# Adjacent score blocks and adjacent value blocks on TensorE, with the loop orders of four engines rearranged

### What does this kernel compute?

```python
def attn_layer(x, Wqkv, qs, ksc, Wo):
    q, k, v = jnp.split(x @ Wqkv, 3, -1)            # 16 heads of 64
    q = l2norm(q) * qs
    k = l2norm(k) * ksc
    q = q * cos * scale + rotate_half(q) * sin * scale
    k = k * cos / scale + rotate_half(k) * sin / scale
    out = local_attention(q, k, v)                  # windows of 32, one back; softmax of 8 * q.k, masked
    return out @ Wo

def ffn_layer(x, g, bln, W1, b1, W2, b2):
    xn = (x - mu) / jnp.sqrt(var + 1e-05) * g + bln
    a, gate = jnp.split(xn @ W1 + b1, 2, -1)
    return a * jax.nn.gelu(gate, approximate=False) @ W2 + b2

for i in range(6):
    x = attn_layer(shift_tokens(x), ...) + x
    x = ffn_layer(shift_tokens(x), ...) + x
```

### What was edited?

No function is altered; only the order of the calls in the main loops. TensorE: the two score blocks stand side by side, as do the two transposes of p, the two value blocks and the two halves of the output projection; the feed-forward centring and variance come ahead of the scores, the gates ahead of the transposes of p, and the mask is written just ahead of the scores of its own tile. ScalarE: the explicit Gelu load ahead of the copy of block 0 of p is gone (all those calls now run before the first tile), and `ffn_gelu(g, 0)` stands between the copies of blocks 0 and 1 of p; the explicit Exp load stands between the two copies of v, from iteration 9 on only; both copies of v stand ahead of the exponential. VectorE and GpSimd are reordered as well.

```diff
@@ -437,23 +437,23 @@
                     tables(*SPLIT_STEP[g])
 
             for g in range(-4, G + 1):
-                if live(g + 4):
-                    table_half(g + 4)
-                if live(g + 1):
-                    add_halves(g + 1, 0, 1)
+                if live(g):
+                    add_halves(g, 1, 1)
+                    unit(g, 0)
+                    unit(g, 1)
+                if live(g + 1):
+                    add_halves(g + 1, 0, 0)
+                if live(g + 2):
+                    table_half(g + 2)
                 if live(g - 1):
                     ffn_inv_deviation(g - 1)
                     ffn_diagonal(g - 1)
                 if live(g + 1):
                     fold_squares(g + 1)
+                    add_halves(g + 1, 0, 1)
                     add_halves(g + 1, 1, 0)
-                    add_halves(g + 1, 1, 1)
-                    unit(g + 1, 0)
-                    unit(g + 1, 1)
                 if live(g + 4):
                     weights(g + 4)
-                if live(g + 2):
-                    add_halves(g + 2, 0, 0)
 
         @block.scalar
         def _(act):
@@ -602,53 +602,54 @@
                     weights_high(*SPLIT_STEP[g])
 
             act.wait_ge(in_prm, 16)
-            for g in range(-5, G):
-                if live(g):
-                    ffn_scale(g)
-                if live(g + 2):
-                    square(g + 2, 3)
-                    evac_v(g + 2, 0)
+            for g in range(-22, G + 9):
                 if live(g + 1):
                     probabilities(g + 1)
-                if live(g):
-                    load_table(ACT.Gelu, g)
-                if live(g + 1):
                     evac_p(g + 1, 0)
                 if live(g):
                     ffn_gelu(g, 0)
-                if live(g + 2):
-                    evac_v(g + 2, 1)
+                if live(g + 1):
+                    evac_p(g + 1, 1)
                 if live(g):
                     ffn_gelu(g, 1)
                     ffn_gelu(g, 2)
                 if live(g + 1):
-                    evac_p(g + 1, 1)
-                if live(g + 5):
-                    weights(g + 5)
-                if live(g + 1):
                     evac_o(g + 1, 0)
+                    evac_o(g + 1, 1)
                 if live(g + 2):
                     carry_k(g + 2)
-                if live(g):
-                    load_table(ACT.Exp, g)
                 if live(g + 3):
                     square(g + 3, 0)
-                if live(g + 1):
-                    evac_o(g + 1, 1)
+                if live(g + 2):
+                    evac_q(g + 2, 0)
                 if live(g + 3):
                     square(g + 3, 1)
                 if live(g + 2):
-                    evac_q(g + 2, 0)
                     evac_q(g + 2, 1)
+                if live(g + 1):
+                    ffn_square(g + 1)
+                    ffn_scale(g + 1)
+                if live(g + 2):
+                    evac_k(g + 2, 0, 0)
                 if live(g + 3):
                     square(g + 3, 2)
                 if live(g + 2):
-                    evac_k(g + 2, 0, 0)
                     evac_k(g + 2, 0, 1)
+                if live(g + 3):
+                    square(g + 3, 3)
+                if live(g + 2):
                     evac_k(g + 2, 1, 0)
                     evac_k(g + 2, 1, 1)
-                if live(g + 1):
-                    ffn_square(g + 1)
+                if live(g + 6):
+                    weights(g + 6)
+                if live(g + 22):
+                    load_table(ACT.Gelu, g + 22)
+                if live(g + 3):
+                    evac_v(g + 3, 0)
+                if live(g - 9):
+                    load_table(ACT.Exp, g - 9)
+                if live(g + 3):
+                    evac_v(g + 3, 1)
 
         @block.tensor
         def _(pe):
@@ -983,53 +984,50 @@
             pe.wait_ge(masks_ready, 3)
             pe.wait_ge(cleared, 7)
             for g in range(-3, G):
-                if live(g + 2):
-                    project(g + 2, 1)
-                if live(g + 1):
-                    transpose_q(g + 1, 0)
+                if live(g + 1):
                     transpose_q(g + 1, 1)
+                if live(g):
+                    ffn_centre(g)
+                if live(g + 1):
+                    transpose_k(g + 1, 0)
                 if live(g + 2):
                     project(g + 2, 2)
                 if live(g + 1):
-                    transpose_k(g + 1, 0)
                     transpose_k(g + 1, 1)
-                if live(g):
-                    project_o(g, 1)
-                if live(g + 1):
-                    scores(g + 1, 0)
-                if live(g):
-                    ffn_centre(g)
-                if live(g + 1):
-                    scores(g + 1, 1)
+                if live(g + 2):
+                    project(g + 2, 3)
+                if live(g + 1):
+                    mask_scores(g + 1)
                 if live(g):
                     ffn_variance(g)
+                if live(g + 1):
+                    scores(g + 1, 0)
+                    scores(g + 1, 1)
                 if live(g + 2):
-                    project(g + 2, 3)
                     project(g + 2, 4)
+                    project(g + 2, 5)
                 if live(g):
                     ffn_spread(g)
-                if live(g + 2):
-                    project(g + 2, 5)
-                if live(g + 1):
-                    transpose_p(g + 1, 0)
-                if live(g):
                     ffn_gates(g, 1)
                     ffn_gates(g, 0)
                 if live(g + 1):
+                    transpose_p(g + 1, 0)
+                    transpose_p(g + 1, 1)
                     values(g + 1, 0)
-                    transpose_p(g + 1, 1)
-                if live(g + 2):
-                    mask_scores(g + 2)
+                    values(g + 1, 1)
+                    transpose_o(g + 1, 0)
                 if live(g):
                     ffn_out(g)
                 if live(g + 1):
-                    transpose_o(g + 1, 0)
-                    values(g + 1, 1)
+                    transpose_o(g + 1, 1)
                     project_o(g + 1, 0)
+                    project_o(g + 1, 1)
                 if live(g + 3):
                     project(g + 3, 0)
-                if live(g + 1):
-                    transpose_o(g + 1, 1)
+                if live(g + 2):
+                    transpose_q(g + 2, 0)
+                if live(g + 3):
+                    project(g + 3, 1)
             for j in range(OUT_TILES):
                 back(j)
 
@@ -1363,61 +1361,58 @@
                 v.tensor_tensor(yout[:, j, :], yout[:, j, :], x1[:, t, :], ALU.add).then_inc(y_ready, 1)
 
             for g in range(-2, G + 1):
-                if live(g):
-                    row_sums(g)
-                if live(g + 1):
-                    square_sums(g + 1)
+                if live(g + 1):
+                    inv_norms(g + 1, 0)
+                    inv_norms(g + 1, 1)
                 if live(g - 1):
                     ffn_gated(g - 1, 0)
                 if live(g + 1):
-                    guard_sums(g + 1)
+                    inv_norms(g + 1, 2)
                 if live(g):
                     inv_sums(g)
+                if live(g + 1):
+                    inv_norms(g + 1, 3)
+                if live(g):
+                    output(g, 0)
                 if live(g - 1):
                     ffn_gated(g - 1, 1)
                 if live(g + 1):
-                    inv_norms(g + 1, 0)
+                    inv_norms(g + 1, 4)
                 if live(g - 1):
                     ffn_gated(g - 1, 2)
-                if live(g + 1):
-                    inv_norms(g + 1, 1)
                 if live(g):
-                    output(g, 0)
-                if live(g + 1):
-                    inv_norms(g + 1, 2)
-                    inv_norms(g + 1, 3)
+                    output(g, 1)
+                if live(g + 1):
+                    inv_norms(g + 1, 5)
+                    inv_norms(g + 1, 6)
+                    inv_norms(g + 1, 7)
                 if live(g - 1):
                     ffn_add_x(g - 1)
-                if live(g + 1):
-                    inv_norms(g + 1, 4)
-                    inv_norms(g + 1, 5)
                 if live(g + 2):
                     round_x(g + 2)
-                if live(g + 1):
-                    inv_norms(g + 1, 6)
-                if live(g + 2):
                     rest_of_x(g + 2)
-                if live(g + 1):
-                    inv_norms(g + 1, 7)
                 if live(g):
-                    output(g, 1)
+                    add_x(g)
                 if live(g + 2):
                     rotate(g + 2, 0)
                     rotate(g + 2, 1)
                     rotate(g + 2, 2)
                 if live(g):
-                    add_x(g)
+                    ffn_variances(g)
+                if live(g + 2):
```

(31 more changed lines are left out.)

### What did one profiled run look like?

The page is one execution under the profiler, slowest core; times in us unless marked ns, Lnnn a source line. Parts: engine busy times, 40 slices in busy tenths (PEclk is TensorE's granted clock), DMA queues, the critical chain, the costliest instruction groups (busy, mean ns, idle before and its releaser), DMA issues.

```text
span 483.7 us, 12068 instructions; the slowest of 8 cores (480.7 to 483.7 us)
## 1 busy us (share of the span) xinstructions
PE 420.7 (87%) x4579; PEld 334.6 (69%) x4599; DVE 361.4 (75%) x799; ACT 332.9 (69%) x598; POOL 325.2 (67%) x241
## 2 busy tenths in 40 slices
PE   3768387999999998999979989899899999999675
PEld 2535265787787786877757768777677787787564
DVE  4797765758888788788777887888878878878332
ACT  3551044368887797797867977889778788887652
POOL 6277247386966868869668697696796876756200
PEclk9967576899999999999999999999999999999995
DMA  6862614141552544534618436175263542251300
GB/s 171 227 205 79 203 43 89 44 89 54 122 135 86 131 128 138 132 89 101 160 47 203 128 106 136 50 215 140 81 131 91 150 115 78 56 131 47 86 1 16
DMA packets 24775, 53.66 MB, mean 111 GB/s; under 512 B 2800, under 2 KB 7024, under 8 KB 24720
## 3 DMA queue, kind: packets, MB, share of 16 engines
q1 hardware_dynamic: 24720, 52.91, 41.6%
HBM read 42.08 MB, written 10.81 MB: 109 GB/s over the span
## 4 chain that ended last, share of the span: by engine, by line
PE 52%; POOL 21%; issue 12%; DVE 8%; ACT 5%; DMA 1%; SPq 0%; POOLq 0%; DVEq 0%
PE ps L818 11%; PE ps L811 10%; POOL u L376 7%; PE ps L906 6%; PE ps L864 6%; PE ps L926 6%; POOL u L389 5%; PE ps L965 4%; POOL sq L382 3%; PE ps L974 2%; ACT pr L571 2%; POOL tabl L367 2%; POOL frs L394 1%; POOL fdiag L399 1%; DMA tr<-in_x 1%
## 5 line engine op out<-in xcount | busy, mean ns | idle before, releaser
L1248 DVE TENSOR_TENSOR tr<-ps,tabl 128x1024 f32<-128x1024 f32 x80 | 96.2, 1222 | 40.5 <-ACT sq L541 40.5
L389 POOL TENSOR_TENSOR u<-u,rn 128x1024 f32<-128x1024 f32 x40 | 75.4, 1906 | 73.6 <-DVE rn L1055 73.6
L376 POOL TENSOR_TENSOR u<-tr 128x512 f32<-128x512 f32 x80 | 101.1, 1281 | 11.4 <-DVE tr L1248 11.4
L541 ACT ACTIVATE sq<-ps 128x512 f32<-128x512 f32 x80 | 47.9, 599 | 53.4 <-PE ps L811 51.3
L811 PE MATMUL ps<-whi,xs 128*128 128x512 f32 x240 | 77.2, 404 | 0.0
L811 PE MATMUL ps<-wlo,xs 128*128 128x512 f32 x120 | 57.1, 476 | 5.6 <-DVE xs L1235 2.5
L567 ACT ACT_TABLE_LOAD x40 | 51.3, 1283 | 0.7
L811 PEld LDWEIGHTS ps<-whi,xs 128*128 128x128 f32 x240 | 46.8, 195 | 6.7
L382 POOL TENSOR_TENSOR sq<-sq 128x1024 f32<-128x1024 f32 x20 | 47.6, 2382 | 4.6 <-ACT sq L541 4.6
L563 ACT ACTIVATE kT<-ps 64x512 f32<-64x512 f32 x80 | 47.3, 591 | 2.2 <-PE ps L818 0.8
L906 PE MATMUL ps<-vf,pT 128*32 128x128 f32 x1280 | 44.8, 282 | 0.9 <-ACT pT L576 0.7
(11 more groups left out here) (186 smaller groups left out, 830.2 us busy)
## 6 DMA issues: line engine op xcount, KB each, us to landing
vf<-v_scratch SPq DMA_DIRECT2D x80, 256.0 KB, 5.3
v_scratch<-vs SPq DMA_DIRECT2D x20, 512.0 KB, 2.7
wraw<-in_wqkv SPq DMA_DIRECT2D x18, 512.0 KB, 7.9
wo<-in_wo SPq DMA_DIRECT2D x6, 512.0 KB, 7.7
w<-in_w SPq DMA_DIRECT2D x6, 341.0 KB, 8.6
w<-in_w SPq DMA_DIRECT2D x6, 192.0 KB, 8.9
od<-in_w SPq DMA_DIRECT2D x3, 341.0 KB, 5.0
tr<-in_x SPq DMA_DIRECT2D x3, 256.0 KB, 7.2
```

The costliest lines, as they stand in the source:

```text
L376: pool.tensor_tensor(uh[:, j, :, :, lo], th[:, j, :, 0, :, lo], th[:, j, :, 1, :, hi], ALU.add).then_inc(added, 1)
L389: pool.tensor_tensor(x, x, rn[:, g % 2, j * H:(j + 1) * H].unsqueeze(2).broadcast_to([P, H, DH]), ALU.mult).then_inc((q_normed, k_normed)[ ...
L541: act.activation(sq[:, c * 512:c * 512 + 512], ps[:, QK_BANK[c], :], ACT.Square).then_inc(squared, 1)
L1248: v.tensor_tensor(tr[:, c, :, :].rearrange("p s (h d) -> p s h d", d=DH), q, cs, ALU.mult).then_inc(rotated, 1)
```

### How fast was the old version?

| | |
|---|---|
| time, median of 2 runs | 487.07 us (486.43 to 487.7) |
| time of the profiled execution | 485.3 us |
| span of its slowest core | 483.7 us (all cores 480.7 to 483.7) |
| mean granted TensorE clock, all cores | 0.934 to 0.945 |
| busy: TensorE matmul | 420.7 us, 87% |
| busy: VectorE | 361.4 us, 75% |
| busy: ScalarE | 332.9 us, 69% |
| busy: GpSimd | 325.2 us, 67% |
| ScalarE table loads | 40 from `load_table`, 51.3 us in all |

### Did it help?

Slower: a run takes 17.0% more time than it did.

| | before | after |
|---|---|---|
| time, median | 486.35 us (8 runs) | 569.58 us (9 runs) |
| ratio to before, 95% interval | | 1.1704 [1.1683, 1.1725] |
| span of the profiled core | 483.7 us | 568.0 us |
| mean granted TensorE clock, all cores | 0.934 to 0.945 | 0.911 to 0.933 |
| step, from the row maxima | 19.46 us | 23.67 us |

The kernel is 83 us, 17%, slower. A step is the time from one tile to the next. The 19 steps between the first and the last row maxima now take 449.8 us instead of 369.8 us. That is 80 of the 83 us, so the loss is in the steady loop, in every step, and not at either end.

What follows compares the result with a forecast made beforehand. TensorE was taken to bound the steady part, 19 steps of 19.5 us. Costs of 2.3 us less 1.1 of earlier idle gave 1.2 us a step, 24 us over 20 steps, taken as 20: 507 us, range 487 to 519.

Steps and rivals of the forecast that it cites:

- slack: VectorE, ScalarE and GpSimd were said to have several us to spare a step, though their order still decides when TensorE goes on.
- the second copy of p: ScalarE's copy 1 of the transposed probabilities, behind table load and gelu, keeps TensorE's second values block waiting: 1.5 us idle a step.
- the late exponential: The exponential, behind both value copies and the Exp load, ends some 5 us after the scores, not 3.4: 0.6 us idle.
- the adjacent output blocks: Output blocks standing side by side on TensorE were to add some 0.2 us a step.
- The Gelu load between the two copies: On ScalarE the 1.28 us table load, before under the gate matmuls, comes between copies 0 and 1; part of the 1.5 us idle.
- The strongest way to the other side: ScalarE's load hides as block 0's values and the gates stretch over it: 478 us; faster by over 2% had chance 0.10.
- a covered softmax: Two projections and the gates run on TensorE during the softmax, giving back 13 us in the case of 478 us.
- the wait before the spread matmul: TensorE idle 6.9 us between 100 and 460 us before the change; putting the variance ahead of the scores removes it in part.
- the waits for GpSimd's scalings: Later waits, for GpSimd's units, were to shrink when all is later, so 20 us were taken instead of 24.

### Why was the prediction wrong, and what cost the 83 us?

**The direction was right, the size was not.** Forecast were 507 us, 487 to 519, from a step that grows by 1.2 us, taken down to 1.0; measured were 569.58 us and a step that grew by 4.2 us (23.67 against 19.46).

**The step that failed: VectorE, ScalarE and GpSimd were said to have slack, and `xs` was left out of the sum.** The prediction asked of each engine only whether its instructions came in a good order at the durations of before. The main single cause is that two of them did not keep their durations. The change puts the last inverse-norm step, which releases GpSimd's two 1.9 us scalings of `u`, ahead of the two VectorE instructions that write `xs`, the rounded input of the next projections. Beside the scalings these two take 1.38 and 1.89 us instead of 0.29 each. They gate the next projection, and TensorE waits 1.9 us for them in a step (32.4 us from 100 to 540 us). With only that step of VectorE put back behind `xs` the changed kernel took 540.0 us instead of 569.6, and both instructions took 0.29 us again. With the four last inverse-norm steps moved ahead in the kernel before, and nothing else, it took 539.8 us instead of 487, with 41.3 us of waits for `xs`. One takes the effect away, the other produces it without any of TensorE's reordering. `xs` is not all of the miss: with it put back the changed kernel still took 21 us more than the upper end of the forecast.

**The other terms of the sum.** The prediction had three costs, 1.5 us a step for the second copy of p, 0.6 for the late exponential and 0.2 for the adjacent output blocks, together 2.3; TensorE's waits for them were 1.3, 0.66 and 0.3, together 2.3. What it put at nothing was 1.74 us for `xs`, 0.45 for the gates' input (it stands behind VectorE's subtraction of the row maxima from the scores) and 0.37 for the copies of the keys. It also left out that TensorE's work grows by 0.5 us a step, at a granted clock of 0.97 where it was 1.00 before.

**The Gelu load between the two copies: right in size, wrong in what waits for it.** The second copy of p was to cost 1.5 us a step; the trace has 24.1 us in 18.6 steps, 1.3 us. But with both copies ahead of the load the changed kernel took 570.0 us, no less: the wait went to the transposes of output block 0 (28.9 us). Its scaling on VectorE stands behind the first feed-forward product, so it too waits for load and Gelu. Three moves together, `xs` put back, both copies ahead of the load and GpSimd's weight split behind its scalings, gave 539.0 us. With the outputs also put ahead of the products on VectorE the wait moved once more, to the feed-forward output matmuls (19.4 us), and 11 us were gained (528.0). The cost lay in the chain from the exponential over load and Gelu, not in one consumer.

**The late exponential came as predicted.** The 0.6 us a step were 12.3 us in 18.6 steps, 0.66. Starting the exponential sooner, by an earlier Exp load and with one copy of v behind it, took the kernel of the three moves from 539.0 to 523.2 us.

**What table loads cost depends on the order.** With Identity for Gelu, so that no step loads a table, the kernel before took 488.2 us instead of 486.4; the kernel of the three moves took 507.6 us instead of 539.0. The 31 us are some 60% of the 51 us of loads, on an engine that is busy 62% of the time. In the old order the gate matmuls stood behind the first transposes of the probabilities and ran while Gelu's load did; in the new one they are done before the exponential ends (at 292.4 and 293.2 us in one step of the kernel of the three moves).

**The strongest way to the other side** that the prediction named, a covered softmax that gives back its 13 us, did not come: the wait before the spread matmul is gone, but that before the transposes of the probabilities grew from 6.2 us in 18.5 steps to 12.3 in 18.6. The prediction also took 4 us off its sum because the waits for GpSimd's scalings would shrink; these went from 1.4 to 0.5 us.

**The account of the 83 us:** 30 us for `xs` beside GpSimd's scalings, shown by putting it back, and 31 us for the table loads in this order, shown by taking them out after the three moves, of which those besides `xs` gained 1 us. What is left is 19 us (507.6 against 488.2, both without any loads), and 2 us by which the kernel before was faster with its loads than without. On cores 0 to 3 alone, whose granted clock is 0.94 in both, the 19 are 15 us (median spans 499.0 and 484.5). TensorE's waits there are for output block 0 (15.0 us), the scalings (12.4), the gates' input (10.2) and keys and copies (10.6). Its work is not what is longer: it is busy 17.8 us a step there and 18.6 in the kernel before without loads. So the rest lies in waits that the new orders bring; which of the orders brings them no run took apart, and that part stays open.

The shares also depend on the kernel in which they are taken: the same order of `xs` cost 52 us in the kernel before and gave back 30 us in the changed one. The traces show two reasons. In the kernel before, TensorE's work grew by 1.1 us a step besides the waits, at a granted clock of 0.96 instead of 1.00; in the changed one, putting `xs` back made it 0.4 us a step shorter (18.7 to 18.3), and 10.5 us of new waits for the scalings came in.

### What carries over to other kernels?

Before moving an instruction of VectorE, look at what GpSimd does at the new place: a 0.3 us instruction on tensors in SBUF took up to 1.89 us here, as long as the GpSimd instruction beside it, so short critical ones go ahead of the signal that starts a long GpSimd instruction. A wait of TensorE can cost more than its length: after some of these waits of 1.9 to 2.4 us the granted clock fell for about 3 us. A wait that disappears in one place may only have moved to the next consumer; follow the whole chain (load, Gelu, product, output) before a gain is booked. The busy share of an engine does not say whether a table load on it is free; what TensorE has left to do at that moment does.

### What did the runs show of the hardware?

Beside a GpSimd instruction some instructions of VectorE end only when GpSimd's does, others run as always. In the kernel after, beside GpSimd, VectorE's guard and first inverse-norm instruction (128x32, one SBUF input and constants or a column) take 1.17 and 1.18 us, where they took 0.62 and 0.165 as a median before, and each ends 0.03 to 0.04 us behind a GpSimd instruction (at 311.78 and 312.99). The reduction of `sq` is not lengthened beside one (1.22 us, 1.21 in the kernel before):

```profile
306.96 2.49 POOL L376 TENSOR_TENSOR u<-tr 128x512 f32<-128x512 f32 x2
307.04 1.22 DVE L1251 TENSOR_REDUCE ss<-sq 128x32 f32<-128x1024 f32 x1
...
309.41 2.37 POOL L361 TENSOR_TENSOR wlo<-wraw,whi 128x1024 fp32r<-128x1024 f32 x1
...
310.64 1.17 DVE L1255 TENSOR_SCALAR ss<-ss,guard 128x32 f32<-128x32 f32 x1
...
311.73 1.26 POOL L376 TENSOR_TENSOR u<-tr 128x512 f32<-128x512 f32 x1
311.85 1.18 DVE L1046 TENSOR_SCALAR rn<-ss 128x32 int32<-128x32 int32 x1
```

The Trainium skill, page "SBUF — State Buffer", section "SBUF: two separate sides", describes this: VectorE and GpSimd share one pair of ports, held exclusively for a whole instruction by whichever starts first, and on VectorE's side it concerns instructions in a two-port mode, or with two SBUF inputs while GpSimd reads SBUF. The trace agrees for the tensor_tensor with two SBUF inputs, which is held (1.89 us), and the tensor_reduce with one, which is not (1.22). The tensor_scalar instructions are held too (1.38, 1.17 and 1.18 us); in which mode they ran the trace does not show. Read before the prediction, it would have pointed to the missing 1.7 us a step.

TensorE's granted clock can fall after idle time. With `xs` held up in the kernel before, TensorE was idle from 278.1 to 280.6 us, at a granted clock of 1.00; the clock was 0.50 (1.2 GHz) from 282 to 284 us and 1.00 (2.4 GHz) again from 285 us on. Over 100 to 500 us that made 0.96, and TensorE's work took 19.4 us a step instead of 18.2.

A table load took 1.28 us with some 0.02 us on either side of it (a copy ends at 310.81, the load starts at 310.83 and the Gelu at 312.12). The Trainium skill, page "ScalarE: Activation LUTs", section "What ACT_TABLE_LOAD costs", has 1283 ns for the load, as here, and a further 1380 ns of drain for a switch; the latter is not in this trace, and the measurement decides.
